# Convolving 512-channel strips on eight 64x32 TensorE tiles, with more residual places

## What was changed

A strip now holds all 512 channels: input channel r*256 + k*64 + q lies on partition r*64 + q, with four channels k side by side (4 MB, a ring of three). A tap is eight products of 64 rows and 32 columns: r chooses the rows of the array and one of two PSUM banks (output tile t = r), k the 32 columns and output partitions. Strips are taken whole, but the first and last of the reference and the last of the own image in two halves. In the reference TensorE does 5 taps and the sum, ScalarE one tap, VectorE 3. Of the own image TensorE does all 9 taps, except in the last two half strips (6 taps and the sum; VectorE does the product and 2 taps). GpSimd adds no taps. ScalarE sums x from the strips, not partly from the residual places during EM. There are 21 residual places; reloads of the other 11 are issued together after the 14th store. The small tables travel in one array, and small tiles lie in one block. Cluster means of a piece are taken one by one as the pieces end.

```diff
+KT = 4
+R2, Q = 2, 64
+J = Q // 2
+PIECES = ((0, 0, 4), (0, 4, 8), *((g, 0, CR) for g in range(1, S - 1)), (S - 1, 0, 4), (S - 1, 4, 8),
+          *((g, 0, CR) for g in range(S, SETS - 1)), (SETS - 1, 0, 4), (SETS - 1, 4, 8))
+PRODUCT_TAP = (1, 1)
+ADDED_TAPS = ((1, 2), (2, 1), (2, 2))
+SHARE = (3,) * REF + (0,) * (OWN - 2) + (2, 2)
 KM_FIRST, KM_UNITS = 3, 3
-XBUF = 5
-XIN = 2 * (XR + 1) * W
-SUMMED = 9
-SLOTS = 2 * SUMMED + 1
+XBUF = 3
+XIN = KT * (XR + 1) * W
+SLOTS = 21
+RELOAD = 14
...
+        sets = [x.rearrange("(r k q) (s h) w -> s k r q (h w)", r=R2, k=KT, h=XR) for x in (x_ref, x_own)]
+        def conv_sum(u, t):
+            return ps[:, 2 * (u % 2) + t, 0:pixels(u)]
...
+            def load_piece(u):
+                g, a, b = PIECES[u]
+                if g >= XBUF and a == 0:
+                    sp.wait_ge(conv_ps, LAST_OF[g - XBUF] + 1)
+                    sp.wait_ge(halo, g - XBUF + 1)
+                    if g - XBUF >= S:
+                        sp.wait_ge(sums_done, LAST_OF[g - XBUF] - REF + 1)
+                for k in range(KT):
+                    sp.dma_start(xin[g % XBUF][:, k, 2 * a + 1:2 * b + 1, :].rearrange("c r w -> c (r w)"),
+                                 sets[g // S][g % S, k, :, :, 2 * a * W:2 * b * W]) \
+                        .then_inc(x_tail[k] if a > 0 else x_in[g % XBUF][k], 16)
...
+                if q == RELOAD - 1:
+                    for n in range(SLOTS, 2 * STEPS):
+                        sp.wait_ge(stored[n % SLOTS], 16 * slot_dmas(*outputs[n - SLOTS]))
+                        load_residual(*outputs[n])
...
+            for u in range(REF, ALL):        # ScalarE, own image
+                if u < ALL - 1:
+                    sum_inputs(u)
+                take_own(u)
-                if e < SUMMED:
-                    sum_residual(e)
+                if e == 0:
+                    sum_inputs(ALL - 1)
...
-                for i in range(2):
...
-                    mm = pe.matmul(dst[:, :, 1:] if kx == 0 else dst, taps[:, 2 * t + i, tap, :],
-                                   tap_input(g, i, ky, kx), start=n == 0, stop=last)
+                for k in range(KT):
+                    if n == 0:
+                        arrived(pe, u, k)
+                    for r in range(R2):
+                        dst = tile_sum(u, r, k)
+                        mm = pe.matmul(dst[:, :, 1:] if kx == 0 else dst, taps[Q * r:Q * (r + 1), k, 3 * ky + kx, :],
+                                       tap_input(u, k, ky, kx)[Q * r:Q * (r + 1)], start=n == 0, stop=last)
...
+            def reference_image():           # TensorE
+                for u in range(REF):
+                    n = len(pe_taps(u))
+                    conv_unit(u, 0)
+                    if u > 0:
+                        sum_unit(u - 1)
+                        steps_ = len(chunks_of(u - 1)) // 2 + 1
+                    for m in range(1, n):
+                        conv_unit(u, m)
+                        if m - 2 in range(steps_):
+                            gram_step_of(u - 1, m - 2)
+                sum_unit(REF - 1)
+                for n in range(len(chunks_of(REF - 1)) // 2 + 1):
+                    gram_step_of(REF - 1, n)
...
-            for tap in own_taps:             # VectorE, own image
-                half_tap(*tap)
+            for u in range(REF, ALL):
+                if SHARE[u]:
+                    added_taps(u)
```

More of the change, by code:

```diff
@@ L33 @@
 FEAT = 2 * K
[L34 to L58, removed]
+PIECES = ((0, 0, 4), (0, 4, 8), *((g, 0, CR) for g in range(1, S - 1)), (S - 1, 0, 4), (S - 1, 4, 8),
+          *((g, 0, CR) for g in range(S, SETS - 1)), (SETS - 1, 0, 4), (SETS - 1, 4, 8))
+ALL = len(PIECES)
+REF = sum(g < S for g, _, _ in PIECES)
+OWN = ALL - REF
+LAST_OF = [max(u for u in range(ALL) if PIECES[u][0] == g) for g in range(SETS)]
+FIRST_OF = [min(u for u in range(ALL) if PIECES[u][0] == g) for g in range(SETS)]
+PRODUCT_TAP = (1, 1)
+ADDED_TAPS = ((1, 2), (2, 1), (2, 2))
+PE_ORDER = ((0, 1), (0, 2), (0, 0), (1, 0), (2, 0), (1, 1), (1, 2), (2, 1), (2, 2))
+SHARE = (3,) * REF + (0,) * (OWN - 2) + (2, 2)
+KM_FIRST, KM_UNITS = 3, 3
 WARM = 4, 4
@@ L64 @@
 WARM_GATES = 3, 3, 3
-C_ID, C_U, C_COEF = 0, 128, 256
+C_SEL = 0
+C_WD = C_SEL + J
+C_BN = C_WD + 9 * KT
+C_WC = C_BN + 4 * 2 * TILES
+C_WU = C_WC + N * N
+C_FIRST = C_WU + 2 * TILES
+C_ID = C_FIRST
+C_U = C_ID + P
+C_COEF = C_U + W
 C_SEED = C_COEF + H
@@ L168, in build, with ring @@
         slots = sb("slots", [P, (SLOTS - 1) * SLOT])
-        above = [(SLOTS - 1) * SLOT]
+        low_end = [0]
         def early(size):
[L172 to L179, removed]
+            low_end[0] += size
+            return slots[:, low_end[0] - size:low_end[0]]
+        def ring(at):
+            return slots[:, at:at + XIN].rearrange("p (k r w) -> p k r w", k=KT, w=W)
+        early_sizes = 3 * XIN + 2 * KT * CN + KT * 9 * J + 2 * TILES * CN + 2 * TILES * P \
+            + 2 * TILES * TILES * P + P + 3 * TILES * P + TILES * TILES * P
+        early((SLOTS - 1) * SLOT - early_sizes)
+        ring_at = [0, 0, 0]
+        ring_at[1] = low_end[0]
+        early(XIN)
         xT = early(2 * TILES * P).rearrange("p (h c) -> p h c", h=2)
@@ L185, in build @@
         gsum = early(TILES * TILES * P).rearrange("p (a c) -> p a c", a=TILES)
+        ring_at[2] = low_end[0]
+        early(XIN)
+        late_tables = low_end[0]
+        taps = early(KT * 9 * J).rearrange("p (k n g) -> p k n g", k=KT, g=J)
+        acc = early(2 * KT * CN).rearrange("p (a k n) -> p a k n", a=2, k=KT)
+        xp = early(2 * TILES * CN).rearrange("p (a t n) -> p a t n", a=2, t=TILES)
+        ring_at[0] = low_end[0]
+        early(XIN)
+        xin = [ring(at) for at in ring_at]
         junk = xp[:, :, :, :].rearrange("p a t n -> p (a t n)")
-        assert above[0] >= 0
-        EARLY_SLOT = above[0] // SLOT
+        assert low_end[0] == (SLOTS - 1) * SLOT
         interp = sb("interp", [P, XR, W])
@@ L293, in build @@
         weights_in = sem("weights_in")
-        taps_ready = [sem(f"taps_ready{t}") for t in range(TILES)]
+        taps_ready = sem("taps_ready")
         pads_ready = sem("pads_ready")
@@ L297, in build @@
         bn_root = sem("bn_root")
-        x_in = [sem(f"x_in{r}") for r in range(XBUF)]
+        x_in = [[sem(f"x_in{r}_{k}") for k in range(KT)] for r in range(XBUF)]
+        x_tail = [sem(f"x_tail{k}") for k in range(KT)]
         halo = sem("halo")
@@ L400, in in_psum @@
[L400 to L436, removed]
+        def shared_before(u):
+            return sum(SHARE[v] > 0 for v in range(u))
@@ new lines, in taps_before, with tap_number, chunks_of, pixels @@
+        def taps_before(u):
+            return KT * sum(SHARE[:u])
+        def tap_number(u, n, k):
+            return taps_before(u) + 2 * SHARE[u] * (k // 2) + 2 * n + k % 2 + 1
+        def chunks_of(u):
+            g, a, b = PIECES[u]
+            return range(CHUNKS // S * g + a * WC // P, CHUNKS // S * g + b * WC // P)
+        def pixels(u):
+            return (PIECES[u][2] - PIECES[u][1]) * WC
+        def conv_strip(u, t):
+            g, a, b = PIECES[u]
+            at = (g - S) * CN
+            return conv[:, t, at + a * WC:at + b * WC]
@@ new lines, in conv_sum, with summed, tap_input, arrived @@
+        def conv_sum(u, t):
+            return ps[:, 2 * (u % 2) + t, 0:pixels(u)]
+        def summed(u, k):
+            return acc[:, u % 2, k, 0:pixels(u)]
+        def tap_input(u, k, ky, kx):
+            g, a, b = PIECES[u]
+            r = slice(2 * a + ky, 2 * b + ky - 1, 2)
+            return xin[g % XBUF][:, k, r, 1:W - 2:2] if kx == 0 else xin[g % XBUF][:, k, r, kx - 1:W:2]
+        def arrived(eng, u, k):
+            g, a, b = PIECES[u]
+            if a > 0:
+                eng.wait_ge(x_tail[k], 16 * sum(PIECES[v][1] > 0 for v in range(u + 1)))
+            else:
+                eng.wait_ge(x_in[g % XBUF][k], 16 * (g // XBUF + 1))
@@ L483, in _ @@
[L483 to L492, removed]
@@ L495, in _, with free_place @@
+            sp.dma_start(cst[:, 0:C_FIRST], consts[:, 0:C_FIRST]).then_inc(tables_in, 16)
+            for u in range(ALL):
+                load_piece(u)
+                if u == 1:
+                    sp.dma_start(cst[:, C_FIRST:], consts[:, C_FIRST:]).then_inc(setup_in, 16)
             for tile, src in ((wg[:, :, :], w_guide), (wgx[:, :, :], w_guide_x), (wf[:, :, :], w_fuse)):
                 sp.dma_start(tile, src).then_inc(weights_in, 16)
+            def free_place(r):
+                first, end = r * SLOT, (r + 1) * SLOT
+                if first <= ring_at[1] < end:
+                    sp.wait_ge(conv_ps, LAST_OF[SETS - 3] + 1)
+                    sp.wait_ge(sums_done, LAST_OF[SETS - 3] - REF + 1)
+                    sp.wait_ge(halo, SETS - 2)
+                if first <= ring_at[1] + XIN < end:
+                    sp.wait_ge(km_done, 1)
+                if first <= ring_at[2] < end:
```

(202 more changed lines are left out.)

421 lines of the change are left out of this document (112 added, 309 removed).

## What the kernel has to compute

```python
# layer 0
c = conv(x, w_down, stride 2, 3x3, groups=256)        # (8, 256, 64, 64), 2 input channels for each output
labels = kmeans(normalised c[0], K=8, 10 iterations)  # clusters of the channels, from image 0 only
v5 = cluster means of c over channels                 # (8, 8, 4096)
mu, var = gmm_fit(v5, N=2, 10 iterations)             # a mixture for each image and cluster
gate = sigmoid(w_conv . mu sorted by var)[cluster of the channel]
up = repeat(gate * c + c, 2, axis=channels) * w_up
x = bilinear_up_x2(up) + x
# layer 1
y = w_fuse @ relu6(w_guide @ mean(x, over pixels))
x = x + relu6(batch_norm(y))[..., None, None]
```

## Baseline

| | before |
|---|---|
| time, median of 2 runs | 492.43 us |
| the profiled execution's own time | 485.24 us |
| its span, slowest core | 483.5 us |
| spans of the 8 cores | 479.1 to 483.5 us |
| PE busy | 367.5 us (76%) |
| DVE busy | 316.0 us (65%) |
| ACT busy | 272.9 us (56%) |
| POOL busy | 118.9 us (25%) |
| DMA moved | 135.85 MB, mean 281 GB/s |

### Profiler output for the unedited kernel

One profiled execution on the slowest core, in us unless ns is written; L12 is line 12 of the kernel. 1 busy time (PEld: TensorE's weight loads), 2 busy tenths in 40 slices (PEclk: granted clock), 3 DMA queues, 4 the chain that ended last, 5 costly groups with the idle time before them and its releaser, 6 DMA issues.

```text
span 483.5 us, 6038 instructions; the slowest of 8 cores (479.1 to 483.5 us)
## 1 busy us (share of the span) xinstructions
PE 367.5 (76%) x1906; PEld 226.6 (47%) x1906; DVE 316.0 (65%) x846; ACT 272.9 (56%) x400; POOL 118.9 (25%) x119
## 2 busy tenths in 40 slices
PE   0777999999989999998989999999777777730000
PEld 0223444444545444332248888998555566620000
DVE  2767888896788888988744455456788777741000
ACT  5446788775647453577714665534777777751000
POOL 1404378666100000026850000000233333300000
PEclk9888999999999999999997999997999999985555
DMA  7999999999948354899559999003899999999994
GB/s 218 330 331 329 333 338 334 325 343 332 346 153 316 147 214 174 265 319 322 205 201 321 339 347 344 19 0 134 265 352 338 304 338 331 329 366 352 353 352 182
DMA packets 20543, 135.85 MB, mean 281 GB/s; under 512 B 2464, under 2 KB 3744, under 8 KB 5152
## 3 DMA queue, kind: packets, MB, share of 16 engines
q1 hardware_dynamic: 20512, 135.47, 82.2%
HBM read 101.91 MB, written 33.55 MB: 280 GB/s over the span
## 4 chain that ended last, share of the span: by engine, by line
PE 38%; DMA 28%; DVE 11%; ACT 6%; issue 4%; ACTq 2%; POOLq 0%; POOL 0%; SPq 0%; DVEq 0%
DMA slots<-x_ref 13%; DMA out<-slots 9%; PE ps L811 8%; PE ps L860 8%; DMA slots<-x_own 6%; PE ps L1059 5%; PE ps L964 3%; DVE ps L1162 3%; PE ps L932 3%; DVE slots L1502 2%; DVE slots L1162 2%; PE ps L891 2%; PE ps L804 2%; PE ps L905 2%; ACT slots L646 2%
## 5 line engine op out<-in xcount | busy, mean ns | idle before, releaser
L811 PE MATMUL ps<-slots 128*64 128x504 f32 (+1 forms) x528 | 135.4, 639 | 17.2 <-DMA slots<-x_ref 14.1
L1162 DVE SCALAR_TENSOR_TENSOR ps<-slots,wd,ps 128x512 f32<-128x512 f32 x116 | 78.7, 750 | 29.6 <-ACT ps L626 28.4
L1502 DVE SCALAR_TENSOR_TENSOR slots<-ps,scale,slots 128x1024 f32<-128x1024 f32 x62 | 76.8, 1279 | 25.5 <-PE ps L1059 18.8
L572 POOL TENSOR_TENSOR slots<-slots 128x504 f32<-128x504 f32 (+1 forms) x60 | 74.9, 1276 | 44.9 <-ACT slots L646 29.8
L1059 PE MATMUL ps<-interp,pairs 128*128 128x256 f32 x256 | 59.5, 385 | 25.0 <-DVE slots L1502 25.0
L811 PEld LDWEIGHTS ps<-slots 128*64 128x64 f32 x528 | 36.8, 140 | 87.1 <-issue 83.2
L748 ACT ACTIVATE slots<-slots,shift 128x2048 f32<-128x2048 f32 x31 | 62.1, 2002 | 17.1 <-DVE slots L1502 11.2
L588 POOL TENSOR_TENSOR interp<-cst 128x1024 f32<-128x1024 f32 x16 | 30.0, 1897 | 140.1 <-PE ps L1059 139.9
L1059 PEld LDWEIGHTS ps<-interp,pairs 128*128 128x128 f32 x256 | 47.7, 191 | 33.9 <-issue 27.9
L626 ACT ACTIVATE ps<-slots,wd 128x512 f32<-128x512 f32 x48 | 33.0, 719 | 30.5 <-DMA slots<-x_ref 23.9
L860 PE MATMUL ps<-conv,cst 128*128 128x256 f32 x168 | 46.3, 422 | 0.0
(11 more groups left out here) (208 smaller groups left out, 412.6 us busy)
## 6 DMA issues: line engine op xcount, KB each, us to landing
slots<-x_ref SPq DMA_DIRECT2D x16, 2048.0 KB, 18.1
slots<-x_own SPq DMA_DIRECT2D x16, 2048.0 KB, 12.7
slots<-x_own SPq DMA_DIRECT2D x27, 1024.0 KB, 19.0
out<-slots SPq DMA_DIRECT2D x27, 1024.0 KB, 22.2
slots<-x_own SPq DMA_DIRECT2D x4, 960.0 KB, 7.1
out<-slots SPq DMA_DIRECT2D x4, 960.0 KB, 4.9
late_slot<-x_own SPq DMA_DIRECT2D x1, 1024.0 KB, 5.1
out<-late_slot SPq DMA_DIRECT2D x1, 1024.0 KB, 24.5
```

What stands on the lines that cost most here:

```text
L572: pool.tensor_tensor(dst, of, dst, ALU.add).then_inc(pool_tap_done, 1)
L811: mm = pe.matmul(dst[:, :, 1:] if kx == 0 else dst, taps[:, 2 * t + i, tap, :], tap_input(g, i, ky, kx), start=n == 0, stop=last)
L1162: dve.scalar_tensor_tensor(dst, tap_input(g, i, ky, kx), wd[:, 2 * t + i, k:k + 1], so_far, ALU.mult, ALU.add).then_inc(tap_done, 1)
L1502: m = dve.scalar_tensor_tensor(dst, up[:, at], scale[:, 2 * t + i:2 * t + i + 1], dst, ALU.mult, ALU.add)
```

## Measured

New time over old: 3.071, so slower.

| | before | after |
|---|---|---|
| time, median | 490.65 us (10 runs) | 1505.2 us (11 runs) |
| ratio | | 3.071 (95%: 3.063 to 3.080) |
| span of the profiled execution | 483.5 us | 1502.8 us |
| PE busy | 367.5 us | 464.4 us |
| DVE, ACT, POOL busy | 316.0, 272.9, 118.9 us | 262.9, 217.8, 41.1 us |

A forecast was written before the change was run, and what follows sets the result against it. Cores were taken to wait by turns for loads and engines until the convolutions end, with DMA bounding the kernel's end. 492.4 - 29 (earlier last product) - 6.7 (residual places) = 457 us, range 445 to 476.

The forecast's parts named there:

- The failed step: Image loading: 12.5 us for each 4 MB strip at 335 GB/s, all sixteen strips loaded by about 205 us.
- The way to slower: Convolution products: only four of eight tiles stream at once, tap 1.94 us, kernel about 515 us; slower by over 2%: 0.07.
- A tap of 512 channels costs 0.97 us: TensorE convolution: with all eight 64x32 tiles streaming together, 512 channels cost the same 0.97 us as 256.
- k-means begins near 118 us and ends near 178 us: K-means stretch: start near 118 us, end near 178 us, iterations keeping their length while their three units cover twice the channels.
- 41 units after k-means in 35 us, the last product near 215 us: Convolution after k-means: 41 units, some half width, take about 35 us; last product near 215 us, 29 us earlier.
- Two more residual places, 6.7 us: After the gate: 43 transfers of 1.05 MB instead of 45, saving 2.1 MB at 312 GB/s, 6.7 us.

## Afterwards

### Why the prediction was wrong

The forecast was 457 us, between 445 and 476. The kernel went from 490.65 to 1505.2 us because its loads of x ran on 2 of the 16 DMA engines. The change lays input channel r*256 + k*64 + q on partition r*64 + q, so the source of each 1 MB load is two blocks of 64 channels, a pattern whose slowest dimension is 2. DMA share 0.13 and 54 GB/s stood for 1240 us, where the kernel before had share 1.00 and 335 GB/s; the 67 MB of the two images landed at 1272 us. Three measurements carry this; the order of the channels differs in them, so they count for the time and not for the output. The same pattern put into the loads of the kernel before, with nothing else of the change, took 1519.6 us. The changed kernel with a slowest dimension of 8 had share 0.51 and 213 GB/s and took 590.3 us. With one even run of 128 partitions it had share 1.00 and 331 to 336 GB/s and took 466.4 us. In the traces 2, 8 and 16 packets were under way at once with these three patterns, and a packet of 8 KB took 0.31 us (median) with each. The rule in the Trainium skill, "DMA: Bandwidth & Descriptors", section "Why a DMA increments its semaphore by 16 and not by 1", is that the largest number up to 16 that divides the slowest dimension of both sides sets the engines; the traces agree, with shares of 0.13, 0.51 and 1.00 for 2, 8 and 128.

Point by point:

- **The failed step: "12.5 us for a 4 MB strip (4.19 MB at 335 GB/s), the sixteen strips are loaded by about 205 us".** The rate of 335 GB/s was taken from loads of another shape. The change rewrites the source pattern, and the forecast priced the new loads by their bytes alone. They moved 54 GB/s: a strip took four times 19.2 us, 77 us, and the sixteen were in at 1272 us. With full-rate loads too 205 us was early: the last load of x was issued at 209.4 us, when a place in the ring of three was free, and landed about 13 us later.
- **The way to slower.** The one that was named was that only four of eight tiles stream at once, 515 us. (Its own terms, 29 us in k-means and 35 us behind it on top of 457 us, add up to 521 us.) The tiles were not at fault, and no way by the loads was listed; so a slowdown of 1015 us lay outside all that was considered.
- **A tap of 512 channels costs 0.97 us.** Right. With full-rate loads three taps took 2.94 us in 48 records on eight tiles, where three taps of 256 channels took 2.92 us in 12 records on two.
- **k-means begins near 118 us and ends near 178 us.** Even with full-rate loads it began at 126.0 us (129.25 us before) and ended at about 189 us (190 us before), so the forecast was 8 to 11 us too early. The iterations did keep their length, 4.84 us where they took 4.78 us.
- **41 units after k-means in 35 us, the last product near 215 us.** A unit is one tap of one strip. With full-rate loads the last product came at 235.3 us, 9.5 us earlier than before and not 29 us. The units took 31 us. What had been left out are the cluster means: they need the result of k-means, come after it on TensorE, and take 12.6 us there before the last product. In the kernel before the chain in this part went through VectorE and ScalarE and then waited 15.5 us for the last strip of x, which landed at 236.6 us; most of the cluster means ran beside that chain, and only 1.0 us of them stood in it, behind the last strip.
- **Two more residual places, 6.7 us.** With full-rate loads the time from the end of the last convolution product to the end of the span was 227.8 us (235.8 to 463.6) against 237.6 us (245.9 to 483.5), 9.8 us less. The size is near; that all of it is due to the places was not tested by itself.

With the load pattern alone put right, the kernel took 466 us, inside the range, where 457 us had been forecast. That it lies inside is no proof of the rest of the forecast. The time it foresaw to win was 36 us; won were 22 us, against 488.6 us for the kernel before in the same session, and in the profiled executions 9.5 us up to the last convolution product (29 us forecast) and 10 us behind it (6.7 us forecast).

The plain repair, to issue the two blocks of 64 partitions as separate loads, gave 520.3 us, still 6.7% above before. It filled all 16 engines, but at 227 to 230 GB/s. The kernel before with its loads cut into 64 partitions likewise fell from 333 to 214 GB/s and took 571.9 us. The Trainium skill states in "SBUF — State Buffer", section "Door 1: The DMA port swizzle", that partitions 0 to 63 reach only 8 of the 16 ports of SBUF, as do 64 to 127, and it gives about 218 GB/s as the limit for 8 ports. The trace with 214 GB/s agrees. The other agrees only roughly: 227 to 230 GB/s are 4 to 6% above that limit, and later in its loading, from 190 to 246 us, the same kind of load had 260 GB/s, for which no run here shows the cause. What both traces do show is that a packet of 8 KB took 0.58 and 0.64 us in place of 0.31 us, with all 16 engines busy.

### What to carry to other kernels

When a change rewrites the access pattern of a load, price the load anew: write both sides as sizes and strides, merge what merges, and look at the slowest dimension and at how many partitions are reached; the bytes alone say nothing. In a profile the sign is a DMA share at a fraction of sixteenths (0.13, 0.51) with the queue never idle, and an issue that lasts as long as a transfer. To split 128 partitions into blocks of 64 is no free repair, since each half is written at some two thirds of the rate; the channels should be assigned so that all 128 partitions lie at one stride in DRAM, which here needs another map of channels to tiles. Of slowest dimensions up to 16 only 2 and 8 were run, so whether 16 is enough is not shown.

### What the runs showed of the hardware

- The rate of a load with few engines was 27 GB/s for each engine (54 GB/s with 2, 213 GB/s with 8), with a packet of 8 KB in 0.31 us; with 16 and all partitions it was 335 GB/s, 21 GB/s for each. So 8 engines already gave 64% of the full rate.
- Loads of 64 partitions kept all 16 engines busy by the profile, at 214 to 230 GB/s in the first 105 us (260 GB/s later in one kernel). A DMA share of 1.0 is no proof of full rate; the GB/s row beside it is.
- Eight 64x32 tiles streamed together in float32: 16 records of a tap in 0.93 to 0.98 us, where four records on two 128x64 tiles took 0.97 us.
